# Quantized feed-forward, pass two: last third of the gate evicted by VectorE, the sigmoid rounded by GpSimd, two scales computed as a pair, and the first chunk's products issued before the maximum is known

## What was changed

VectorE evicts the last third of each chunk's gate in place of ScalarE. GpSimd, which had no work in pass two, rounds the sigmoid in place of VectorE. The scales of up and gate are computed by four operations on two columns instead of eight on one. TensorE issues chunk 0's products of pass two before and between the steps that spread the maxima. The sigmoid's table is asked for before the pass. Ahead of the last scale TensorE gets 10 products that serve nothing but to keep it busy, and 7 behind it.

```diff
@@ -2312,7 +2312,8 @@
     rnd, unrnd = sb("rnd", [P, 1]), sb("unrnd", [P, 1])
     sc = sb("sc", [P, 16])
     col = lambda n: sc[:, n:n + 1]
-    X_S, X_R, U_S, U_R, G_S, G_R, U_F, G_F, G_U, H_S, H_R, H_F, O_U, O_S, O_R, O_F = range(16)
+    X_S, X_R, U_S, G_S, U_R, G_R, U_F, G_F, G_U, H_S, H_R, H_F, O_U, O_S, O_R, O_F = range(16)
+    both = lambda n: sc[:, n:n + KINDS]
     OUT = X_R
 
 
@@ -2409,6 +2410,15 @@
 
                 steps(step_x, NCH)
 
+                def round_sigmoid(it, j):
+                    pool.wait_ge(siged[j], past(it + 1))
+                    pool.tensor_scalar(sigq[j], sig[j], 65536.0, 65535.0, ALU.mult, ALU.min)\
+                        .then_inc(sig_rounded[j], 1)
+
+                for it in range(NCH // 2):
+                    for j in range(2):
+                        round_sigmoid(it, j)
+
             @block.vector
             def _(dve):
                 norm_moments(dve)
@@ -2477,16 +2487,18 @@
                 dve.tensor_reduce(highest[:], maxima[:].rearrange("p n s c -> p n (s c)"), AX, ALU.max)\
                    .then_inc(found, 1)
                 spread_highest(KINDS)
-                scale_of(everywhere[:, 0:1], col(X_S), col(U_S), col(U_R))
-                scale_of(everywhere[:, 1:2], col(X_S), col(G_S), col(G_R))
-                dve.tensor_tensor(col(U_F), col(U_R), col(X_S), ALU.mult)
-                then(dve.tensor_tensor(col(G_F), col(G_R), col(X_S), ALU.mult))
-                dve.sem_inc(ready, 1)
-
-                def round_sigmoid(it, j):
-                    dve.wait_ge(siged[j], past(it + 1))
-                    dve.tensor_scalar(sigq[j], sig[j], 65536.0, 65535.0, ALU.mult, ALU.min)\
-                       .then_inc(sig_rounded[j], 1)
+                then(dve.tensor_scalar(both(U_S), everywhere, col(X_S), None, ALU.mult))
+                then(dve.tensor_scalar(both(U_S), both(U_S), 1.0 / 32767.0, 1e-12, ALU.mult, ALU.max))
+                then(dve.reciprocal(both(U_R), both(U_S)))
+                dve.tensor_scalar(both(U_F), both(U_R), col(X_S), None, ALU.mult).then_inc(ready, 1)
+
+                def keep_last(it, j):
+                    c = it * 2 + j
+                    dve.wait_ge(last_made[j], past(it + 1))
+                    if c == 0:
+                        dve.wait_ge(ready, 2)
+                    dve.tensor_scalar(gateq[:, c * FC + WIDE:c * FC + FC], bank2[j][1], col(G_F), None, ALU.mult)\
+                       .then_inc(last_gate_kept[j], 1)
 
                 def multiply_sigmoid(it, j):
                     dve.wait_ge(sig_rounded[j], past(it + 1))
@@ -2502,7 +2514,7 @@
                 def step_ug(it, j):
                     at(it, j, -3, find_h, NCH)
                     at(it, j, -2, multiply_sigmoid, NCH)
-                    at(it, j, -1, round_sigmoid, NCH)
+                    at(it, j, 0, keep_last, NCH)
 
                 steps(step_ug, NCH, after=2)
                 for j in range(2):
@@ -2597,6 +2609,7 @@
                     at(it, j, 2, round_x, NCH)
 
                 steps(step_x, NCH)
+                act.preload_act_table(ACT.Sigmoid)
                 act.wait_ge(ready, 2)
 
                 def keep_up(it, j):
@@ -2605,6 +2618,7 @@
                     act.activation(upq[:, bass.ds(c * FC, WIDE)], up01, keep(c), scale=col(U_F)).then_inc(up_kept, 1)
 
                 def sigmoid(it, j):
+                    act.wait_ge(gate_kept, past(it * 2 + j + 1))
                     act.wait_ge(last_gate_kept[j], past(it + 1))
                     act.wait_ge(times[j], past(it))
                     act.sem_inc(passed, 1)
@@ -2618,8 +2632,6 @@
                     act.wait_ge(last_made[j], past(it + 1))
                     act.activation(upq[:, bass.ds(c * FC + WIDE, CH)], bank2[j][0], keep(c), scale=col(U_F))\
                        .then_inc(last_up_kept[j], 1)
-                    act.activation(gateq[:, bass.ds(c * FC + WIDE, CH)], bank2[j][1], ACT.Identity, scale=col(G_F))\
-                       .then_inc(last_gate_kept[j], 1)
 
                 def step_ug(it, j):
                     at(it, j, 0, keep_up, NCH)
@@ -2644,14 +2656,19 @@
             def _(pe):
                 spreads = [0]
 
-                def spread_highest(kinds):
-
+                def turn_highest(kinds):
                     n = spreads[0] = spreads[0] + 1
                     pe.wait_ge(found, n)
                     pe.transpose(row[0:kinds], highest[:, 0:kinds], m.ident[:]).then_inc(in_row, 1)
-                    pe.wait_ge(diagonal_made, n)
+
+                def spread_row(kinds):
+                    pe.wait_ge(diagonal_made, spreads[0])
                     pe.matmul(everywhere[:, 0:kinds], ones2[0:kinds], diagonal[0:kinds, 0:kinds], start=True, stop=True)\
                       .then_inc(spread, 1)
+
+                def spread_highest(kinds):
+                    turn_highest(kinds)
+                    spread_row(kinds)
 
                 keep_busy(pe, m, up01[:, 0:CH], 14)
                 pe.wait_ge(started, 1)
@@ -2693,28 +2710,50 @@
                     at(it, j, 0, expand, NCH)
 
                 steps(step_x, NCH)
-                spread_highest(KINDS)
+
+                def again_up(it, j):
+                    c = it * 2 + j
+                    pe.wait_ge(up_kept, past(c))
+                    for o in range(2):
+                        last = up(o, up01[:, o * CH:o * CH + CH], (chunk_x(x_high, c), x_low(c)))
+                    last.then_inc(up_made, 1)
+
+                def again_gate(it, j):
+                    c = it * 2 + j
+                    pe.wait_ge(gate_kept, past(c))
+                    for o in range(2):
+                        last = gate(o, gate01[:, o * CH:o * CH + CH], (chunk_x(x_high, c), x_low(c)))
+                    last.then_inc(gate_made, 1)
+
+                def again_last(it, j):
+                    x = chunk_x(x_high, it * 2 + j), x_low(it * 2 + j)
+                    pe.wait_ge(last_up_kept[j], past(it))
+                    pe.wait_ge(last_gate_kept[j], past(it))
+                    up(2, bank2[j][0], x)
+                    gate(2, bank2[j][1], x).then_inc(last_made[j], 1)
+
+                pe.wait_ge(seen[0], past(NCH))
+                again_up(0, 0)
+                turn_highest(KINDS)
+                pe.wait_ge(seen[1], past(NCH))
+                again_gate(0, 0)
+                spread_row(KINDS)
+                pe.wait_ge(seen[2], past(NCH))
+                again_last(0, 0)
                 for it in range(NCH // 2):
                     for j in range(2):
-                        c = it * 2 + j
-                        x = chunk_x(x_high, c), x_low(c)
-                        pe.wait_ge(up_kept, past(c))
-                        for o in range(2):
-                            last = up(o, up01[:, o * CH:o * CH + CH], x)
-                        last.then_inc(up_made, 1)
-                        pe.wait_ge(gate_kept, past(c))
-                        for o in range(2):
-                            last = gate(o, gate01[:, o * CH:o * CH + CH], x)
-                        last.then_inc(gate_made, 1)
-                        pe.wait_ge(last_up_kept[j], past(it))
-                        pe.wait_ge(last_gate_kept[j], past(it))
-                        up(2, bank2[j][0], x)
-                        gate(2, bank2[j][1], x).then_inc(last_made[j], 1)
+                        if (it, j) != (0, 0):
+                            again_up(it, j)
+                            again_gate(it, j)
+                            again_last(it, j)
                 spread_highest(1)
                 pe.wait_ge(up_kept, past(NCH))
                 pe.wait_ge(h_rounded, past(NCH - 5))
                 keep_busy(pe, m, up01[:, 0:CH], 32)
+                pe.wait_ge(o_seen, 4 + NCH - 3)
+                keep_busy(pe, m, m.B[0][:, 0:CH], 10)
                 spread_highest(1)
+                keep_busy(pe, m, m.B[0][:, 0:CH], 7)
 
                 for n in range(PIECES):
                     pe.wait_ge(unrounded_o, n + 1)
```

## The computation

```python
def act_qdq(x):
    scale = jnp.maximum(jnp.max(jnp.abs(x)) / 32767, 1e-12)
    return jnp.clip(jnp.round(x / scale), -32768, 32767) * scale
def fixed_qdq_u16(x):
    return jnp.clip(jnp.round(x * 65536), 0.0, 65535.0) / 65536

x = act_qdq(layernorm(x))                       # 8192 tokens x 128
up = act_qdq(x @ lpbq_dequant(w_up).T)          # 8192 x 384
gate = act_qdq(x @ lpbq_dequant(w_gate).T)      # 8192 x 384
sig = fixed_qdq_u16(jax.nn.sigmoid(gate))
gate = act_qdq(gate * sig)
o = act_qdq(gate * up)
return o @ lpbq_dequant(w_down).T
```

## Baseline

| What | before |
|---|---|
| median of 3 runs | 1624.15 us |
| profiled execution: its own time | 1625.1 us |
| its span, slowest core (5) | 1623.3 us |
| spans of the 8 cores | 1602.8 to 1623.3 us |
| PE busy | 1431.9 us (88%) |
| DVE busy | 923.2 us (57%) |
| ACT busy | 904.5 us (56%) |
| POOL busy | 703.4 us (43%) |

### One profiled run, no edit

How to read it: one execution, slowest core, us unless ns; L and a number is a source line. 1 busy time by engine, 2 the same in 40 slices (tenths; PEclk the granted TensorE clock), 3 DMA queues, 4 the chain that set the end, 5 groups by cost and what they waited for, 6 DMA issues and landing times. The chain is left out here.

```text
span 1623.3 us, 34350 instructions; the slowest of 8 cores (1602.8 to 1623.3 us)
## 1 busy us (share of the span) xinstructions
PE 1431.9 (88%) x13799; PEld 1062.5 (65%) x13799; DVE 923.2 (57%) x1813; ACT 904.5 (56%) x1584; POOL 703.4 (43%) x714
## 2 busy tenths in 40 slices
PE   5889997999999999999899999799963878687786
PEld 4456664888788888887477777587751556254363
DVE  6546666431231230220699999697798677484573
ACT  6634454465565564564788888522986342263452
POOL 5047665856654653654333333272000420282571
PEclk9878899999999999999799999999996899799998
DMA  6101121000000000000000000000203530000000
GB/s 186 48 28 29 30 86 31 1 1 0 1 1 1 1 1 0 1 1 0 21 22 22 16 22 11 2 1 1 117 20 98 125 82 1 14 2 19 9 9 20
DMA packets 33418, 43.72 MB, mean 27 GB/s; under 512 B 15550, under 2 KB 22380, under 8 KB 32492
## 3 DMA queue, kind: packets, MB, share of 16 engines
q1 hardware_dynamic: 32108, 41.41, 8.9%
q10 hardware_dynamic: 1152, 0.11, 0.1%
HBM read 34.18 MB, written 5.24 MB: 24 GB/s over the span
## 5 line engine op out<-in xcount | busy, mean ns | idle before, releaser
L1097 DVE TENSOR_TENSOR l0f_xs_lo<-A,l0f_xs_hi 128x512 fp32r<-128x512 f32 x16 | 11.0, 691 | 262.1 <-ACT l0f_xs_hi L1038 262.1
L1851 POOL TENSOR_TENSOR l1x_kx<-l1x_kT,l1x_head_of 128x512 f32<-128x512 f32 x64 | 65.9, 1040 | 157.3 <-ACT l1x_kT L1966 80.3
L909 POOL TENSOR_TENSOR l0f_hid_lo<-l0f_value,l0f_hid_hi 128x512 fp32r<-128x512 f32 x64 | 82.6, 1291 | 89.6 <-ACT l0f_hid_hi L1059 89.6
L903 POOL TENSOR_TENSOR l0f_mid_lo<-l0f_value,l0f_mid_hi 128x512 fp32r<-128x512 f32 x64 | 82.2, 1294 | 53.9 <-ACT l0f_mid_hi L1055 53.9
L898 POOL TENSOR_TENSOR l0f_hid_lo<-l0f_value,l0f_hid_hi 128x512 fp32r<-128x512 f32 x64 | 81.9, 1291 | 54.5 <-ACT l0f_hid_hi L1048 52.3
L1888 DVE TENSOR_REDUCE l1x_top<-A 128x16 f32<-128x1024 f32 x64 | 78.2, 1222 | 13.1 <-PE A L2031 8.8
L769 PE MATMUL B<-vd,memory_cT 64*64 64x68 f32 x2048 | 83.2, 237 | 1.4 <-issue 1.3
L628 DVE TENSOR_TENSOR memory_cT<-A,memory_decay 128x512 f32<-128x512 f32 x64 | 44.2, 691 | 68.2 <-PE A L758 68.0
L769 PEld LDWEIGHTS B<-vd,memory_cT 64*64 64x64 f32 x2048 | 73.5, 147 | 14.1 <-issue 14.1
L2100 PEld LDWEIGHTS B<-l1x_vd,l1x_pT 128*64 128x64 f32 x2048 | 65.2, 138 | 26.6 <-issue 24.8
L1893 DVE TENSOR_TENSOR l1x_prob<-A,l1x_top 128x1024 f32<-128x1024 f32 x64 | 78.4, 1225 | 4.0 <-PE B L2090 0.7
(11 more groups left out here) (604 smaller groups left out, 4465.4 us busy)
## 6 DMA issues: line engine op xcount, KB each, us to landing
l1f_spill<-l1f_work SPq DMA_DIRECT2D x6, 768.0 KB, 3.3
X<-in_x SPq DMA_DIRECT2D x16, 256.0 KB, 9.9
gates_ctxT<-in_ctxT SPq DMA_DIRECT2D x4, 1024.0 KB, 7.0
memory_ctxT<-in_ctxT SPq DMA_DIRECT2D x16, 256.0 KB, 2.8
l1f_after_x<-l1f_spill SPq DMA_DIRECT2D x4, 768.0 KB, 5.8
early_h<-in_l0f_h SPq DMA_DIRECT2D x2, 1024.0 KB, 8.0
early_xctxT<-in_ctxT SPq DMA_DIRECT2D x8, 256.0 KB, 2.6
l1x_ctxT<-in_ctxT SPq DMA_DIRECT2D x8, 256.0 KB, 2.8
```

The lines of the kernel that those rows point to most:

```text
L903: pool.tensor_tensor(mid[j][LO][:, o], value[j][:, o], plain(mid[j][HI][:, o]), ALU.subtract)\
L909: pool.tensor_tensor(hid[j][LO][:, o], value[j][:, o], plain(hid[j][HI][:, o]), ALU.subtract)\
L1851: pool.tensor_tensor(kx[t % 2][:], k[:, :, None, :].broadcast_to([P, 2, E, S]), head_of_4[:, None, :, None].broadcast_to([P, 2, E, S]), AL ...
```

## On the chip

Change in run time: +2.3%.

The changed kernel took 1659.15 us (median; 1651.29 in its profiled execution) against 1625.05 us of the kernel before: the ratio is 1.0231, with a 95% interval of 1.0168 to 1.0294. It is slower, by about 2.3%, though the interval leaves open whether by 2% or more; the forecast was 1615 us.

A forecast was written before the change was run, and what follows sets the result against it. Pass two was taken as bound by ScalarE, then by engines near 4.2 us a chunk. Chunks saving 4.5 us, start 3, tail losing 0 to 2, busy products 0.5: about 7 us off, 1617; forecast 1615 us, range 1600 to 1627.

The forecast's parts named there:

- The step that failed: GpSimd's sigmoid rounding in pass two: 2.73 ns a column, about 4.2 us for 1536 columns, the same as TensorE.
- the strongest way to slower: Pass two: GpSimd's strided 16-bit conversion takes 5.6 us and sets the pass, 1638 us; slower by over 1% had chance 0.07.
- The ring of buffers: Pass two's two sigmoid buffers: sigmoid, rounding, product, eviction of the next gate but one, about 8.2 us for two chunks.
- its place as the limit: Pass two: ScalarE, 4.62 us a chunk, falls to about 4.05 us without the gate's last eviction; TensorE becomes the next limit.
- The start: Start of pass two: chunk 0's products ready with the scales, TensorE on to chunk 1 earlier, 3 us saved, loaded table included.
- The products that keep TensorE busy at the last scale: At the last scale: extra TensorE products may bring 0.5 us.
- The 0.20 for faster and 0.73 for no change: Whole kernel: chance 0.20 of faster by over 1%, 0.73 of within 1%.
- the next limit: TensorE in pass two: a product every 0.23 us, 18 in 4.14 us a chunk.

The follow-up runs named there:

- the kernel with only the start and end parts: Kernel before plus chunk 0's products ahead of the scales, paired scales, early table load, products keeping TensorE busy: 1622.54 us against 1625.72, ratio 0.9975.

## Looking back

### Why the prediction was wrong

**The cause.** Pass two is set by GpSimd. Each chunk's rounding of the sigmoid takes it 7.35 us where 4.2 had been forecast, and the period is 7.43 us in place of 4.62; pass two grew from 88.2 to 129.8 us. With the rounding alone put back on VectorE the kernel took 1625.64 us against 1625.72 for the kernel before (ratio 1.0004, 0.998 to 1.0029): the rounding's place explains the whole loss.

**The step that failed** is the price of that rounding: "A two-operation tensor_scalar over 1152 columns took it 3.15 us, 2.73 ns a column; 1536 columns make about 4.2 us". The row was misread. It is of line 939 of the kernel, and that line has one operation; the two-operation one is line 937, the row just ahead of it in the trace of before:

```python
pool.tensor_scalar(lq[:], lq[:], 7.0, -8.0, ALU.min, ALU.max).then_inc(lq_step, 1)    # line 937
...
pool.tensor_scalar(lq[:], lq[:], ROUND, None, ALU.add).then_inc(lq_step, 1)           # line 939
```

```profile
395.26 1.15 POOL L937 TENSOR_SCALAR early_h<-early_h 128x1152 f32<-128x1152 f32 x1
396.49 3.15 POOL L939 TENSOR_SCALAR early_h<-early_h 128x1152 f32<-128x1152 f32 x1
```

So the 3.15 us were the price of a single addition, and the minimum with a maximum took 1.15 us. A row of the trace says tensor_scalar and not which operations it has: they have to be read in the source. The price needed was of a multiplication with a minimum. Three things came on top of a single operation, a second one, the stride of the output, and the wait for VectorE, which the forecast had put at nothing:

| Part of one rounding | us |
|---|---|
| one multiplication by a constant, 1536 columns: 4.54 measured with the strided output and the minimum left out, less the 0.44 of the stride | 4.10 |
| the minimum as a second operation (5.83 - 4.54) | 1.29 |
| output with a stride of two 16-bit words (5.83, less 5.39 with packed output) | 0.44 |
| waiting for VectorE's multiplication (7.35, less 5.83 of the first rounding, which has none beside it) | 1.52 |
| sum | 7.35 |

The 4.2 us were thus right for a single multiplication with a packed output (4.10) and nothing else. Rows that would have said more stood in the same trace of before: the row used for the slow case, a comparison with a multiplication, took 1.93 us for 512 columns, and with a fixed part of 0.2 us (16 columns took 0.20) that is 3.4 ns a column, 5.4 us for 1536: the 5.39 us measured with a packed output. The forecast made 5.6 us of it (three times 1.93 is 5.8), put that down to a conversion with a strided output, and gave it only as the strongest way to slower. Writing f32 in place of 16-bit integers changed nothing (5.390 and 5.387 us), and the stride costs 0.44 us.

**The strongest way to slower** had the right engine, for a reason that is mostly wrong, and less than half the size: 5.6 us a rounding, which sets the pass, and 1638 us. The missing part is that GpSimd stands still while VectorE multiplies two operands out of SBUF. In the changed kernel each multiplication starts 0.04 to 0.05 us ahead of the next rounding, since both were released by the rounding before: all roundings but the first pay 1.52 us, 15 times in a row. The first, which has only an eviction out of PSUM beside it, took 5.83 us on every core. With VectorE's maximum cut to 16 columns the others still took 7.35 us, and the last rounding of the pass takes 7.33 us with TensorE, ScalarE and the transfers idle beside it: it is the multiplication that GpSimd waits for.

**The ring of buffers.** The forecast had taken sigmoid, rounding, multiplication and eviction of the next gate but one as a ring of 8.2 us for two chunks, level with GpSimd. With 7.35 us it is not the ring but GpSimd itself that is full: it starts the next rounding 0.08 us behind the last, and VectorE waits 3.36 us for each. That the sigmoid waits for an eviction on VectorE (3.28 us a chunk) is where ScalarE's idle time shows; with the rounding put back on VectorE and the same order, that wait falls to 0.78 us a chunk and the period to 4.94 us.

**What was right.** ScalarE did lose its place as the limit: with the rounding back on VectorE it is busy for 52.12 of 60 us. The start was forecast to bring 3 us; the kernel with only the start and end parts had pass two in 84.34 us against 88.21, 3.9 us. The products that keep TensorE busy at the last scale were to bring 0.5 us; the end of the stage got shorter by 1.4 us there and by 2.1 us in the changed kernel. Together these do not show for certain in the time of the whole kernel, ratio 0.9975 (0.9948 to 1.0003). Moving the eviction to VectorE while the rounding stays there costs those 4 us again, as VectorE then works 60.00 of 60 us.

**The sum.** From the first multiplication of the pass to the last there are 15 periods, of 7.43 us in place of 4.70 in the mean: 41.0 us more. Of these 22.8 are the 15 waits of 1.52 us; the rest is the rounding's own 5.83 us, which is over 4.70 by itself. Ahead of the first multiplication the pass lost 0.7 us: the gain of the start went into the first rounding, which took 5.83 us where VectorE's took 1.06. So pass two grew by 41.6 us and not, as forecast, shrank. The end of the stage takes 2.1 us off: 39.5 us in the traces. The medians of the whole kernels are 34 us apart, as more of the executions of the kernel before had cores that came late to this stage.

**The 0.20 for faster and 0.73 for no change** rested on that one row. An engine that gets all of a per-chunk job needs a close price when its forecast time equals the next limit; here the tensor_scalar rows in the same trace ran, behind a fixed 0.2 us, from 0.8 ns a column (the minimum with a maximum) through 2.6 (the addition, the row used) and 3.4 (a comparison with a multiplication) to 4.6 (the normalisation in pass one, 128 columns in 0.79 us): 1.5 to 7.3 us for 1536 columns.

### What to carry to other kernels

Price work that moves to GpSimd by a row with the same pair of operations, which the source line shows and the row doesn't; take off the fixed part before scaling, and take the dearest of the candidates if there is no such row. The Trainium skill, page "GPSIMD Engine Reference", section "Engine selection", sends elementwise work to VectorE, and here VectorE's rounding was 1.08 us against GpSimd's 5.83. Then look at what VectorE does in those moments: an operation with two inputs in SBUF stops GpSimd, or is stopped by it, so count its time into GpSimd's period, while a maximum or an eviction out of PSUM costs nothing. An idle engine is not a free one until its period with the work and these stops is under the present limit.

### What the runs showed of the hardware

- The time of GpSimd's tensor_scalar depends on its operations. For 1536 columns: multiplication 4.54 us with the strided output (4.10 with the stride taken off, not run), multiplication with minimum 5.83 us with it and 5.39 us packed. For 1152 columns, f32: one addition 3.15 and 3.14 us, a minimum with a maximum 1.15 us, less than half of the single addition. Why that pair is so cheap was not tried.
- Its output's type made no difference (f32 5.390 us, packed 16 bits 5.387 us); a stride of two on the 16-bit output cost 0.44 us.
- VectorE's multiplication of two SBUF operands (1.74 to 1.76 us) beside it: the later of the two waits. GpSimd lost 1.39 to 1.56 us, VectorE 3.25 us. The maximum over 1536 columns, one input, cost GpSimd nothing, and so, to 0.02 us, did the eviction out of PSUM (7.35 us with one beside the rounding, 7.33 without).
- The Trainium skill, page "SBUF — State Buffer", section "SBUF: two separate sides", has the shared ports as a lock held for the whole instruction. The waits in the traces are of that kind but somewhat shorter than what was left of the record of the instruction waited for: 1.39 of 1.56 us, and 3.25 of 4.4 us.
- A VectorE operation can show as 4.99 us of busy time with 1.74 us of work in it: the wait is inside the record and not in the idle column.
